# VectorE weight sums spread over four products, and output projection weights requested four blocks ahead

## What was changed

LEAD, the number of matmuls of a pass before attention starts, goes from 56 to 80. `on_vector`, which says for which units VectorE builds the cross operands and the sums, now holds for the two units after a down unit, for the first down unit right behind an up unit, and for unit 1. `sum_operands` builds one operand at a call and is called behind four different products of the unit before. Of the output projection's weights, blocks 0 and 1 are still requested at the last up unit; blocks 2 and 3 at the first projection, and each later one four blocks ahead in place of six.

```diff
--- before.py
+++ after.py
@@ -26,7 +26,7 @@
 WO_RING = 6
 CH = 4
 UNITS = 96
-LEAD = 56
+LEAD = 80
 LAST = 87 * 56 - 28
 STEPS = 260
 NEG_CBOUND = -1.02 / (2.0 * math.sqrt(128.0))
@@ -270,8 +270,8 @@
         assert len(units) == UNITS == 96
         quarters = {"gate": wgd, "up": wud, "down": wdd}
         w_free = [[None] * 4, [None] * 4]
-        w_ready = [[None] * 4, [None] * 4]
-        PLAIN, CROSS, SUM67, DIFF = range(4)
+        w_ready = [[None] * 5, [None] * 5]
+        PLAIN, CROSS, SUM67, DIFF, SUM5 = range(5)
         units *= NP
 
         def set_of(u):
@@ -279,7 +279,8 @@
 
         def on_vector(u):
 
-            return u > 0 and units[u - 1][0] == "down"
+            kinds = [kind for kind, i in units[max(u - 2, 0):u + 1]]
+            return u == 1 or "down" in kinds[:-1] or kinds[-2:] == ["up", "down"]
 
         def load_operands(u, k):
 
@@ -297,20 +298,26 @@
             wait("g", w_ready[s][k])
             w_ready[s][k] = dma("g", l_w[s][k], lambda g: g.dma_start(
                 wab[s][:, 2 * k:2 * k + 2], src, accum_op=ALU.add))
-
-        def sum_operands(u):
+            if k == CROSS:
+                w_ready[s][SUM5] = w_ready[s][CROSS]
+
+        def sum_operands(u, k):
 
             s = set_of(u)
             w = wab[s]
-            wait("v", w_ready[s][PLAIN], w_free[s][DIFF])
-            w_ready[s][DIFF] = op("v", lambda v: v.tensor_sub(w[:, WS1], w[:, W11], w[:, W22]))
-            if on_vector(u):
+            wait("v", w_ready[s][PLAIN])
+            if k == DIFF:
+                wait("v", w_free[s][DIFF])
+                build = lambda v: v.tensor_sub(w[:, WS1], w[:, W11], w[:, W22])
+            if k == SUM67:
                 wait("v", w_ready[s][CROSS], w_free[s][SUM67])
-                w_ready[s][SUM67] = op("v", lambda v: v.tensor_add(
-                    w[:, WS6:WS7 + 1], w[:, W11:W22 + 1], w[:, WS2:WS5 + 1]))
+                build = lambda v: v.tensor_add(w[:, WS6:WS7 + 1], w[:, W11:W22 + 1], w[:, WS2:WS5 + 1])
+            if k == CROSS:
                 wait("v", w_ready[s][SUM67])
-                op("v", lambda v: v.tensor_add(w[:, WS2], w[:, WS2], w[:, W22]))
-                w_ready[s][CROSS] = op("v", lambda v: v.tensor_add(w[:, WS5], w[:, WS5], w[:, W11]))
+                build = lambda v: v.tensor_add(w[:, WS2], w[:, WS2], w[:, W22])
+            if k == SUM5:
+                build = lambda v: v.tensor_add(w[:, WS5], w[:, WS5], w[:, W11])
+            w_ready[s][k] = op("v", build)
 
 
         op("g", lambda g: g.memset(ones[:], 1.0))
@@ -590,7 +597,7 @@
                     add_operands(0, CROSS)
                 if h == 12:
                     w_free[0][DIFF] = proj.used[16]
-                    sum_operands(0)
+                    sum_operands(0, DIFF)
                     add_operands(0, SUM67)
                 if h == 14:
                     w_free[1][:2] = proj.used[17:19]
@@ -599,7 +606,6 @@
 
                 init = dma("y", l_init, lambda y, d=h * 128: y.dma_start(outd[d:d + 128, :], xTd[d:d + 128, :]))
             w_free[1][2:] = [proj.used[19]] * 2
-            load_operands(1, SUM67)
             pro_free = [[t_free[0]], [t_free[1]], list(bank_free[0]), list(bank_free[1])]
             av_free[0] = bank_free[2][0]
 
@@ -669,6 +675,9 @@
                     wait("y", (done_by["v"], done_by["v"].n), out_last[p, DC - 2])
                     final_loaded = dma("y", l_final, lambda y: y.dma_start(
                         final[:], outd[(DC - 2) * 128:(DC - 1) * 128, S // 2:].rearrange("q (t s) -> q t s", s=TS)))
+                if j == 0:
+                    request_wo(2)
+                    request_wo(3)
                 for n in (2 * j, 2 * j + 1):
                     dc = n ^ 1
                     b = staged.pop(dc)
@@ -702,8 +711,9 @@
                         if tile == 0:
                             yield
                     wo_used.append(done)
-                    if n + WO_RING < DC:
-                        request_wo(n + WO_RING)
+
+                    if n + 4 < DC:
+                        request_wo(n + 4)
                     if not plain:
                         add_to_output(p, dc, b, slice(0, 2), added)
                     if n in hooks:
@@ -821,6 +831,10 @@
             def adds(u, k):
                 if u < NP * UNITS and not on_vector(u):
                     add_operands(u, k)
+
+            def sums(u, k):
+                if u < NP * UNITS and (k == DIFF or on_vector(u)):
+                    sum_operands(u, k)
 
             def loads(u, k):
                 if u < NP * UNITS and not (k == SUM67 and on_vector(u)):
@@ -846,8 +860,7 @@
                     wo_gates[2] = done
                 wait("v", done)
                 m1_read = on_u(lambda v, c=C: v.tensor_add(U[:], U[:], ps_f[c][:]))
-                if u + 1 < NP * UNITS:
-                    sum_operands(u + 1)
+                sums(u + 1, DIFF)
                 yield
                 done = yield from product(u, WS6, SUM67, XP6, Dk, True, True, f_free[Dk])
                 if last_up:
@@ -856,16 +869,19 @@
                     request_wo(1)
                 from_u(u, 3, Dk, ALU.subtract, done)
                 adds(u + 1, SUM67)
+                sums(u + 1, SUM67)
                 yield
-                done = yield from product(u, WS5, CROSS, X22, A, False, True, [copied])
+                done = yield from product(u, WS5, SUM5, X22, A, False, True, [copied])
                 free[CROSS] = m5_done = done
                 loads(u + 2, CROSS)
                 to_u(u, 1, A, done)
+                sums(u + 1, CROSS)
                 yield
                 done = yield from product(u, W22, PLAIN, XM4, B, False, True, [m2_read])
                 free[PLAIN] = done
                 loads(u + 2, PLAIN)
                 to_u(u, 2, B, done)
+                sums(u + 1, SUM5)
                 yield
                 done = yield from product(u, WS7, SUM67, XP7, C, True, True, [m1_read])
                 free[SUM67] = done
@@ -874,8 +890,6 @@
                     fop_read[0] = done
                 if last_up:
                     x_read[0] = wo_gates[1] = done
-                    for n in range(2, WO_RING):
-                        request_wo(n)
                 from_u(u, 0, C, ALU.add, done)
                 roles[:] = [Dk, A, B, C]
                 yield
```

## The computation

```python
xn = _layernorm(x, axis=-1)
x = x + _L0_attn_ref(xn, W_q, W_k, W_v, W_o) + _L0_ffn_ref(xn, w_gate, w_up, w_down, s_gate, s_up, s_down)
...
gate = silu(_qmatmul(x, w_gate, s_gate))     # 2048 -> 8192
up = _qmatmul(x, w_up, s_up)                 # 2048 -> 8192
return _qmatmul(gate * up, w_down, s_down)   # 8192 -> 2048
...
out = softmax(Qr @ Kr.T / HEAD_DIM ** 0.5) @ V_rep
return out @ W_o
```

## The kernel as it stood

| What | Value |
|---|---|
| Time, median of 3 runs | 3570.08 us (3562.86 to 3818.64) |
| Profiled execution, its own time | 3576.15 us |
| Span of the slowest core (core 6) | 3574.5 us |
| Spans of the eight cores | 3545.6 to 3574.5 us |
| Mean granted TensorE clock, core 6 | 0.987 |
| PE busy | 3426.1 us (96%) |
| DVE busy | 2370.1 us (66%) |
| POOL busy | 1644.8 us (46%) |
| ACT busy | 1196.5 us (33%) |
| Chain that ended last | PE 82%, DMA 7%, DVE 5%, issue 3%, POOL 2%, ACT 2% |

### Its profile

How to read it: one execution, slowest core, us unless ns; L and a number is a source line. 1 busy time by engine, 2 the same in 40 slices (tenths; PEclk the granted TensorE clock), 3 DMA queues, 4 the chain that set the end, 5 groups by cost and what they waited for, 6 DMA issues and landing times.

```text
span 3574.5 us, 48966 instructions; the slowest of 8 cores (3545.6 to 3574.5 us)
## 1 busy us (share of the span) xinstructions
PE 3426.1 (96%) x15824; PEld 1543.5 (43%) x15824; DVE 2370.1 (66%) x3196; ACT 1196.5 (33%) x1437; POOL 1644.8 (46%) x1551
## 2 busy tenths in 40 slices
PE   5899999999999999999989999999999999999899
PEld 2444444444444444444434444444444444444344
DVE  5368767766776777767733577667776767677533
ACT  4421133343333333343211233443334333433111
POOL 1134345555554555555511255555555555555310
PEclk9999999999999999999999999999999999999999
DMA  8555576687666766576786666677666766686864
GB/s 221 142 110 153 153 208 165 177 147 175 181 172 143 179 175 181 134 172 180 207 206 115 154 176 181 154 150 185 184 152 149 196 172 160 144 200 176 228 123 77
DMA packets 184888, 594.71 MB, mean 166 GB/s; under 512 B 28736, under 2 KB 55360, under 8 KB 180416
## 3 DMA queue, kind: packets, MB, share of 16 engines
q0 software_dynamic: 137088, 500.26, 59.8%
q1 hardware_dynamic: 47552, 91.32, 8.3%
HBM read 326.51 MB, written 109.05 MB: 122 GB/s over the span
## 4 chain that ended last, share of the span: by engine, by line
PE 82%; DMA 7%; DVE 5%; issue 3%; POOL 2%; ACT 2%; SPq 0%; DVEq 0%; ACTq 0%; POOLq 0%
PE ps_f L109 50%; PE ps_f L113 7%; PE ps_s L109 7%; PE ps_av L109 6%; PE ps_k L109 3%; PE ps_s L113 3%; PE ps_av L113 3%; PE ps_m L109 2%; DMA wab<-wd 2%; DMA outT<-ost 1%; DMA q_scr<-kst 1%; DMA x_t<-x_nat 1%; PE ps_m L113 1%; DMA v_scr<-vst 1%; POOL acc L993 1%
## 5 line engine op out<-in xcount | busy, mean ns | idle before, releaser
L109 PE MATMUL ps_f<-xop,wab 128*128 128x512 bf16 x6272 | 1554.1, 381 | 35.9 <-DVE th L740 17.5
L993 POOL TENSOR_TENSOR acc<-acc,expT 128x1024 f32<-128x1024 f32 x320 | 691.6, 2161 | 650.2 <-ACT expT L976 613.3
L109 PEld LDWEIGHTS ps_f<-xop,wab 128*128 128x128 bf16 x6272 | 613.8, 98 | 788.4 <-issue 59.8
L976 ACT ACTIVATE expT<-ps_s,bias,isq_sb 128x1024 bf16<-128x1024 f32 x512 | 616.6, 1204 | 992.1 <-PE ps_s L113 969.3
L109 PE MATMUL ps_f<-fop,wab 128*128 128x512 bf16 x3136 | 777.4, 383 | 49.7 <-DMA wab<-wd 23.8
L109 PEld LDWEIGHTS ps_f<-fop,wab 128*128 128x128 bf16 x3136 | 307.1, 99 | 433.2 <-issue 75.7
L113 PE MATMUL ps_f<-xop,wab 128*128 128x512 bf16 x896 | 340.5, 380 | 0.0
L781 ACT ACTIVATE ost<-ps_f,sd_sb 128x512 f32<-128x512 f32 x256 | 171.7, 689 | 460.6 <-DVE ps_f L804 416.5
L804 DVE TENSOR_TENSOR ps_f<-ps_f,usum 128x512 f32<-128x512 f32 x384 | 265.0, 690 | 76.2 <-PE ps_f L113 65.7
L812 DVE TENSOR_TENSOR usum<-usum,ps_f 128x512 f32<-128x512 f32 x384 | 260.1, 677 | 7.3 <-PE ps_f L113 2.7
L840 DVE TENSOR_TENSOR usum<-m2c,ps_f 128x512 f32<-128x512 f32 x192 | 131.1, 683 | 189.2 <-PE ps_f L113 148.5
(11 more groups left out here) (116 smaller groups left out, 3698.4 us busy)
## 6 DMA issues: line engine op xcount, KB each, us to landing
wab<-wg POOLq DMA_DIRECT2D x317, 512.0 KB, 5.1
wab<-wu POOLq DMA_DIRECT2D x302, 512.0 KB, 5.1
wab<-wd POOLq DMA_DIRECT2D x152, 512.0 KB, 5.1
outT<-ost POOLq DMA_DIRECT2D x127, 512.0 KB, 8.3
x_t<-x_nat SPq DMA_DIRECT2D x16, 1024.0 KB, 9.5
wo_sb<-wo POOLq DMA_DIRECT2D x32, 512.0 KB, 9.4
ring<-wq POOLq DMA_DIRECT2D x16, 512.0 KB, 10.2
q_scr<-kst SPq DMA_DIRECT2D x64, 128.0 KB, 2.4
```

Of the source, the lines that this page charges most:

```text
L109: streams["t"].append(lambda t, o=out, l=lhsT, r=rhs, a=start, z=stop: t.matmul(o, l, r, start=a, stop=z, skip_group_check=True))
L976: e = op("s", lambda s, kk=k, gg=g, rr=r, tt=t: s.activation(expT[:, kk, :], ps_s[:], AF.Exp, bias=bias[:, gg, rr, tt:tt + 1], scale=isq_s ...
L993: summed = op(eng, lambda x, d=acc, o=one, kk=k: x.tensor_add(d[:], o, expT[:, kk, :]))
```

## Expected

The prediction took TensorE to bound the kernel through the feed-forward stage. Its terms, 22 + 5 + 12 + 3, made about 42 us of 3570; it expected 3530 us, between 3503 and 3562.

## Measured

The kernel now needs 2.3% less time.

The changed kernel takes 3487.79 us (median of 5 runs) where the kernel before takes 3570.08 us, 82 us more. The ratio is 0.9774, with a 95% interval of 0.9759 to 0.979, so the change makes the kernel 2.3% faster.

A forecast was written before the change was run, and what follows sets the result against it.

The forecast's parts named there:

- The bound: Through the feed-forward stage TensorE works in all but short gaps; the end moves only by gaps closed and their clock.
- About 22 us: Weight wait before the last down blocks: spreading projection requests and taking weight adds off GpSimd's queue returns about 22 us.
- 12 of the 28.0 us: TensorE's wait on scaled down blocks: sums split over four products, not one 3.3 us run, save 12 of 28.0 us.
- Perhaps 3 us: Attention's later start and the smaller weight and gate waits together give perhaps 3 us.
- About 5 us: Granted clock, 0.97 over 300 us and 0.99 at the end: fewer gaps should return about 5 us.
- The other side: Interleaved sums wait on VectorE for late cross loads, 73 units hold a bank 1.5 us longer: 3653 us; over 2% slower: 0.03.

## Afterwards

### Why the prediction was wrong

Forecast were 3530 us, with 3503 to 3562 as the range; measured were 3487.79 us. The direction was right and the gain was twice the forecast 42 us. The main cause of the measured outcome is that TensorE's pauses in the two passes fell from 98.1 to 31.5 us per core, and the half clock behind them from 15.5 to 2.3 us. About 25 us of the gain come from taking the adding loads off the first down unit of each pass's last chunk (with that alone undone, the mean span rose from 3478.6 to 3504.0 us). About 33 us of pauses and half clock come from the down blocks of the first three chunks, which are the down units and the unit behind them, where either spreading the sums or starting attention 24 matmuls later is enough for most (with neither, those 54 units took 842.3 us; before 845.6, after 811.6). The rest comes from the other gate and up units (16.0 us of pauses and half clock, which go with the later start) and from the starts of the passes (9.0 us, most of it from the units that VectorE took over there).

The forecast was a sum of four terms, and the trace has the same four. For the end of the passes 22 us were forecast, and TensorE's pauses in the last chunk fell by 20.5. For the spread sums it was 12, and the pauses in the down blocks fell by 27.1. For the later start and the smaller waits on weights and the gate step it was 3, and the pauses in all other units fell by 19.0. For the clock it was 5, and the half clock fell by 13.2.

**The bound.** That the end moves only by TensorE's gaps and their clock was right: pauses and clock together account for 79.8 of the 80.9 us.

**"About 22 us" for the end of the passes: right in size, half wrong in cause.** The prediction named two parts, the four projection requests on GpSimd's queue and the adding loads of the first down unit, and put the requests ahead of the loads. With the requests put back as they were, the first down units of the last chunk and their projection blocks took 57.3 us, as in the changed kernel (56.9); with the loads put back they took 82.4, as before (81.6). The size came out because the loads alone held the whole of it. The queue's own lines would have shown it: the last adding load was issued at 1786.18 us and the four requests at 1788.30, behind it. What was late was the transfer of that load, whose product began only at 1808.25 us, in a stretch in which the DMA engines were full; that they were its cause is read from the rows and was not tested by itself.

**"12 of the 28.0 us" for the spread sums: the failed step.** The price of a run of sums was taken from its median parts, 3.3 us. In the traces a run lasts longer. Here is one of the kernel before in the middle of a down unit (start, us, engine, instruction):

```profile
2743.38 2.30 DVE L306 TENSOR_TENSOR wab<-wab 128x1024 bf16<-128x1024 bf16 x1
2745.60 1.21 DVE L309 TENSOR_TENSOR wab<-wab 128x2048 bf16<-128x2048 bf16 x1
2746.92 0.69 DVE L312 TENSOR_TENSOR wab<-wab 128x1024 bf16<-128x1024 bf16 x1
2747.53 2.62 DVE L313 TENSOR_TENSOR wab<-wab 128x1024 bf16<-128x1024 bf16 x1
2750.06 0.69 DVE L804 TENSOR_TENSOR ps_f<-ps_f,usum 128x512 f32<-128x512 f32 x1
```

and what GpSimd, ScalarE and TensorE did beside it:

```profile
2742.38 2.74 POOL L993 TENSOR_TENSOR acc<-acc,expT 128x1024 f32<-128x1024 f32 x1
2747.26 2.33 POOL L993 TENSOR_TENSOR acc<-acc,expT 128x1024 f32<-128x1024 f32 x1 [2.14 <-ACT expT L976]
...
2750.90 0.69 ACT L781 ACTIVATE ost<-ps_f,sd_sb 128x512 f32<-128x512 f32 x1 [3.85 <-DVE ps_f L804]
...
2751.73 0.59 PE L109 MATMUL ps_f<-fop,wab 128*128 128x512 bf16 x2 [1.88 <-ACT ost L781]
```

The run took 2750.15 - 2743.38 = 6.8 us, because its first and last sums each met one of GpSimd's additions for attention. The product's result (L804) came behind it, its scaling behind that, and TensorE stood still for 1.88 us. Over the down blocks such runs took 4.7 us on average in the kernel before. Their length is a large part of the cost and not all of it: of the 39.7 us of pauses and half clock there, 16.3 fell into the 8 units per core whose run took 6 us or more, and 9.0 into the 14 whose run took under 3.6 us, near the forecast price. Why a short run costs something too is not shown. After the change the same result is taken between two of the sums (second pass, corresponding unit):

```profile
2667.48 0.87 DVE L311 TENSOR_TENSOR wab<-wab 128x1024 bf16<-128x1024 bf16 x1
2668.61 0.70 DVE L814 TENSOR_TENSOR ps_f<-ps_f,usum 128x512 f32<-128x512 f32 x1 [0.25 <-PE ps_f L113]
2669.21 1.22 DVE L314 TENSOR_TENSOR wab<-wab 128x2048 bf16<-128x2048 bf16 x1
```

With the spreading alone added to the kernel before, the wait on scaled results fell from 28.0 to 3.7 us, and the down blocks from 845.6 to 807.0 us, not by 12 but by 38.6 (31.6 us of pauses, 6.5 of half clock).

**"Perhaps 3 us" for the later start of attention: the second failed step.** The forecast put it and the smaller waits on weights and the gate step at 3 us together, without a line for the later start. Attention's steps follow the units at a nearly fixed spacing, so its start also sets which steps meet which part of a unit all through the pass. The start moved from 56 to 80 matmuls alone shortened the mean span from 3559.5 to 3522.7 us: 24.1 us in the down blocks, 11.8 in the other units and 5.7 at the starts, of which 3.5 are matmuls moved to later units; the units right behind the down blocks lost 4.5. In the down blocks the runs of sums shrank from 4.7 to 4.2 us on average, and those of 4.8 us or more from 27 to 18 of 48 per core. That is not all of it. Units whose run took 6 us or more lost 2.1 us each before and 1.2 with the later start, and those whose run took under 3.6 us lost 0.66 and 0.23. So runs of the same length cost less too; which other meetings in the unit do that stays open. This effect is not an addition to the spreading: with both undone the down blocks take 842.3 us, with either one between 807.0 and 821.5.

**"About 5 us" for the clock: too small.** It was read from two windows at the ends of the passes. But pauses all through the passes were followed by stretches at half clock (0.5, which is 1.2 GHz): on core 6 before, each of the twelve in the two passes set in during or shortly after a pause of 2.4 to 13.9 us. By the spacing of matmuls those cost 15.5 us before and 2.3 after, 13.2 in all on average over the cores.

**The other side.** The forecast's strongest objection was that the sums would wait for late loads in VectorE's order and hold a bank 1.5 us longer in each of 73 units, for 3653 us. That did not happen: TensorE's waits that end with a weight sum are 1.7 us in two waits. One smaller cost of the spreading shows: the units right behind the down blocks take 99.9 us with the sums spread and 91.7 with them in one run, so that the spreading gives back 8 us there, nearly all of the 9.6 us that it still wins in the down blocks once attention starts later.

### What to carry to other kernels

Price a burst on a busy engine by its length in the trace where it stands, not by the sum of its parts' medians, and look at what it makes late: the result behind it. Where one stream of work is interleaved with another at a fixed spacing, a change of its start is a change of every meeting in the pass; test it alone before a gain is put down to a new order, since two remedies for one gap do not add. A long wait on a transfer is read from when it was issued and how long it took; what stands behind it in the queue need not be its cause, and here was not.

### What the runs showed of the hardware

VectorE's bf16 sums slow down when they overlap GpSimd's tensor operations. On core 6 of the kernel before, of the 1024-wide sums on `wab`, the 207 without overlap all took 0.694 us or less; the 111 with overlap had a median of 1.443 and a maximum of 2.865 us, and 72 of them took over 1 us. VectorE's f32 additions with an operand in PSUM had a median of 0.686 us with and without overlap. The Trainium skill, "SBUF — State Buffer", section on SBUF's two separate sides, says that VectorE and GpSimd share a port pair as an exclusive lock, taken by a VectorE operation with two SBUF inputs against a GpSimd operation that reads SBUF, and that the loser blocks. The trace agrees: of the sums with two SBUF operands that met a GpSimd operation 72 of 111 took over 1 us, and the additions that read PSUM kept their median.

A granted half clock costs less than half of its time if the engine also waits in it. On core 6 before, 64.9 us of the two passes were granted at 0.5 (1.2 GHz), and the matmul spacings of the half clock cost 22.2 us; 20.7 of the 64.9 us were pauses, and half of the other 44.2 is 22.1. The Trainium skill, "TensorE: Matmul & The Clock Gate", section Terms, gives the throttled time times (1 - K/N) as the penalty. That would make 32 us, an estimate by that page; the trace does not agree, and the measured spacing decides for 22.2 here.
